# Four projection chunks in flight at the head instead of two, on two more PSUM banks

### What is the reference?

```python
def reference(x, ctx, ...):              # x, ctx: (32, 128, 1024) float32, four batches for each core
    # 1  attention of layer 0: unprojected, softmax(norm(x) ctx^T) ctx
    x = x + tanh(g_xattn[0]) * attend(layernorm(x), ctx)
    # 2  eight low-rank experts of rank 16, mixed by a softmax router
    x = x + tanh(g_ffn[0]) * 2 * sum_h(8 * softmax(n Wr^T + br)[h] * (n A[h]^T) B[h]^T)   # n = layernorm(x)
    # 3  attention of layer 1, with projections
    K = ctx Wk^T + bk ; Q = layernorm(x) Wq^T + bq
    x = x + tanh(g_xattn[1]) * softmax(Q K^T / 32) ctx
    # 4  quantized gate, up and down products (512 inner channels)
    x = x + tanh(g_ffn[1]) * quant_ffn(layernorm(x))
```

### What was edited?

Four K^T chunks run side by side at the head: each block `ctxT.k` that lands feeds four units where it fed two. Their sums lie in the two banks of `kg`, in `single[1]` and in half of `double[1]`; the first half of four weight chunks is loaded and split early, and the second half of each goes into the same place of `w_parts`, once its first half has been read (`half_done`). Both fillers between the units are gone (the sixteen ahead of the first unit stay, on another bank). The order of the first third of the steps is new on every engine, x.0 is loaded in the middle of ctx^T, and from `project.48` on TensorE's order is as before. The diff, cut to its core:

```diff
@@ -24,53 +24,55 @@
 SCHEDULE = {
     "tensor": """
-project.0-1 project.8-9 warm.0 project.2 project.10 project.3 warm.1 project.11 project.4-7 project.12-15 turn1.0
-scores0.0 project.16-17 turn_probs0.0 project.18-22 pv0.0 turn1.1 project.23 scores0.1 project.24-27 turn2.0
-project.28 low.0 project.29-30 turn_probs0.1 project.31-38 turn_low.0 project.39-42 lora.0 pv0.1 project.43-46 turn1.2
...
+project.0 project.8 project.1 project.9 project.16-17 project.2 project.10 project.18 project.24-26 project.3
+project.11 project.19 turn1.0 project.27 project.4-6 scores0.0 project.7 project.12-13 turn_probs0.0 project.14-15
+project.20 pv0.0 project.21-23 project.28-33 turn2.0 project.34 low.0 project.35-36 turn1.1 project.37-39 scores0.1
+turn_low.0 project.40-41 turn_probs0.1 lora.0 project.42 pv0.1 project.43-45 turn1.2 project.46 scores0.2 turn2.1
...
     "vector": """
-ctxT.0 first.0 ctxT.1 first.2 first.1 ctxT.2-3 first.3 ctxT.4-7 stats1.0 norm1.0 weights.2 bias.0 project.7 scores0.0
-stats1.1 norm1.1 small.0 turn_probs0.0 weights.3 pv0.0 project.15 norm2.0 weights.4 scores0.1 stats1.2 project.23
...
+ctxT.0 first.0 first.2 ctxT.1 first.4 ctxT.2 first.6 stats1.0 ctxT.3 norm1.0 ctxT.4 first.1 ctxT.5-6 first.3 bias.0
+ctxT.7 first.5 scores0.0 small.0 turn_probs0.0 project.7 first.7 pv0.0 stats1.1 weights.4 norm2.0 project.15
...
     "scalar": """
-ctxT.0 first.0 ctxT.1 first.2 first.1 ctxT.2-3 first.3 ctxT.4-7 project.7 weights.2 turn1.0 ctx.0 project.15 scores0.0
...
+ctxT.0 first.0 first.2 ctxT.1 first.4 ctxT.2-3 first.6 first.1 ctxT.4 first.3 ctxT.5-6 turn1.0 ctxT.7 first.5 ctx.0
+first.7 scores0.0 small.0 project.7 turn_probs0.0 weights.4 split_up.0 mean2.0 project.15 project.23 project.31
...
     "sync": """
-ctxT.0 first.0 ctxT.1 first.2 first.1 ctxT.2-3 first.3 ctxT.4-7 x.0 bias.0 w.2 ctx.0 x.1 small.0 w.3 x.2 ctx.1 w.4
...
+ctxT.0 first.0 first.2 ctxT.1 first.4 ctxT.2 first.6 ctxT.3 x.0 ctxT.4-5 first.1 ctxT.6-7 first.3 bias.0 first.5
+first.7 ctx.0 small.0 w.4 x.1 up.0 ctx.1 down.0 w.5 ctx.2 x.2-3 ii.0 w.6-8 ctx.3 w.9-12 row.0 w.13 row.1 w.14-15 row.2
...
 
+        HEAD = 4
+        head_raw = [w_raw[:, n // NH, n % NH * HALF:(n % NH + 1) * HALF] for n in (0, 4, 1, 5, 2, 0, 3, 1)]
+        head_bank = [kg[:, 0, :], kg[:, 1, :], single[1][:, :], double[1][:, 0, :]]
+
+        def k_bank(i):
+
+            return head_bank[i] if i < HEAD else kg[:, i % 2, :]
+
+        def w_tile(parts, i, k):
+
+            if i < HEAD:
+                return parts[:, i // 2, i % 2 * 4 + k % 4, :]
+            return parts[:, i % 2, k, :]
+
+        def head_part(parts, i):
+
+            return parts[:, i // 2, i % 2 * 4:i % 2 * 4 + 4, :].rearrange("p k m -> p (k m)")
+
+
...
         w_hi_done, w_lo_done, chunk_done = event("w_hi_done"), event("w_lo_done"), event("chunk_done")
...
@@ -315,13 +337,12 @@
         @block.sync
         def _(sp):
             def load_chunk(i):
-                if i >= RAW:
-
-                    if i < RAW + 2:
-                        for h in range(NH):
-                            sp.wait_ge(first_lo[NH * (i - RAW) + h], 1)
-                    else:
-                        sp.wait_ge(w_lo_done.sem, w_lo_done.at(i - RAW - 2))
+                if i < HEAD + RAW:
+
+                    for n in ((4, 6), (1, 3), (5, 7))[i - HEAD]:
+                        sp.wait_ge(first_lo[n], 1)
+                else:
+                    sp.wait_ge(w_lo_done.sem, w_lo_done.at(i - RAW - HEAD))
                 sp.dma_start(w_raw[:, i % RAW, :], w_chunks[i if i < KD else KD + g_part(i)[0]].rearrange("p k m -> p (k m)")).then_inc(w_loaded[i % RAW], 16)
                 i, h = divmod(n, NH)
-                sp.dma_start(w_raw[:, i, h * HALF:(h + 1) * HALF], w_chunks[i].rearrange("p (h k) m -> h p (k m)", h=NH)[h]).then_inc(first_loaded[n], 16)
+                if n in (5, 7):
+
+                    sp.wait_ge(first_lo[n - 5], 1)
+                sp.dma_start(head_raw[n], w_chunks[i].rearrange("p (h k) m -> h p (k m)", h=NH)[h]).then_inc(first_loaded[n], 16)
...
@@ -465,8 +489,9 @@
             def upper_first(n):
                 i, h = divmod(n, NH)
                 act.wait_ge(first_loaded[n], 16)
-                nc.scalar.activation(w_hi[:, i, 4 * h:4 * h + 4, :].rearrange("p k m -> p (k m)"), w_raw[:, i, h * HALF:(h + 1) * HALF],
-                                     ACT.Copy).then_inc(first_hi[n], 1)
+                if h == 1:
+                    act.wait_ge(half_done.sem, half_done.at(i))
+                nc.scalar.activation(head_part(w_hi, i), head_raw[n], ACT.Copy).then_inc(first_hi[n], 1)
 
...
                 act.wait_ge(w_loaded[i % RAW], 16 * chunk_load(i))
-                act.wait_ge(chunk_done.sem, chunk_done.at(i - 2))
+                if i < HEAD + 2:
+                    act.wait_ge(chunk_done.sem, chunk_done.at(2 * (i - HEAD) + 1))
+                else:
+                    act.wait_ge(chunk_done.sem, chunk_done.at(i - 2))
                 nc.scalar.activation(w_hi[:, i % 2, :, :].rearrange("p k m -> p (k m)"), w_raw[:, i % RAW, :],
...
@@ -615,7 +643,7 @@
             pe.wait_ge(ones_ready, 1)
             def warm(count):
                 for _ in range(count):
-                    nc.tensor.matmul(single[1][:, 0:P], ones[:, :], ones[:, :], start=True, stop=True)
+                    nc.tensor.matmul(double[0][:, 0, 0:P], ones[:, :], ones[:, :], start=True, stop=True)
 
             warm(WARM)
             pe.wait_ge(ident_ready, 1)
@@ -625,22 +653,24 @@
 
                 i, k = divmod(unit, KD)
 
-                if i <= 1 and k % 4 == 0:
+                if i < HEAD and k % 4 == 0:
                     pe.wait_ge(first_hi[NH * i + k // 4], 1)
                 if k == 0:
-                    if i > 1:
-                        pe.wait_ge(w_lo_done.sem, w_lo_done.at(i - 2))
-
-                    if 2 <= i < KD + 2:
+                    if i >= HEAD:
+                        pe.wait_ge(w_lo_done.sem, w_lo_done.at(i - HEAD))
+
+                    if HEAD <= i < HEAD + 2:
+                        pe.wait_ge(kT_lo_done.sem, kT_lo_done.at(i - HEAD))
+                    elif HEAD + 2 <= i < KD + 2:
                         pe.wait_ge(kT_lo_done.sem, kT_lo_done.at(i - 2))
                     elif i >= KD + 2:
                         pe.wait_ge(gT_done.sem, gT_done.at(i - KD - 2))
-                if i <= 1:
+                if i == 0:
                     pe.wait_ge(ctxT_hi_done.sem, ctxT_hi_done.at(k))
                 if i == KD:
                     pe.wait_ge(kT_lo_done.sem, kT_lo_done.at(k))
                 if i < KD:
-                    bank, of_hi, of_lo = kg[:, i % 2, :], ctxT_hi[:, k, :], ctxT_lo[:, k, :]
+                    bank, of_hi, of_lo = k_bank(i), ctxT_hi[:, k, :], ctxT_lo[:, k, :]
                 else:
                     _, first, last = g_part(i)
                     bank = kg[:, i % 2, 0:(last - first) * PTOK]
@@ -649,15 +679,17 @@
                         bank = bank.rearrange("p (n t) -> p n t", n=PAIRS)
                     else:
                         of_hi, of_lo = kT_hi[:, first, k, :], kT_lo[:, first, k, :]
-                nc.tensor.matmul(bank, w_hi[:, i % 2, k, :], of_hi, start=(k == 0), stop=False)
-                if i <= 1:
+                nc.tensor.matmul(bank, w_tile(w_hi, i, k), of_hi, start=(k == 0), stop=False)
+                if i == 0:
                     pe.wait_ge(ctxT_lo_done.sem, ctxT_lo_done.at(k))
-                nc.tensor.matmul(bank, w_hi[:, i % 2, k, :], of_lo, start=False, stop=False)
-                if i <= 1 and k % 4 == 0:
+                nc.tensor.matmul(bank, w_tile(w_hi, i, k), of_lo, start=False, stop=False)
+                if i < HEAD and k % 4 == 0:
                     pe.wait_ge(first_lo[NH * i + k // 4], 1)
-                ins = nc.tensor.matmul(bank, w_lo[:, i % 2, k, :], of_hi, start=False, stop=(k == KD - 1))
+                ins = nc.tensor.matmul(bank, w_tile(w_lo, i, k), of_hi, start=False, stop=(k == KD - 1))
                 if k == KD - 1:
                     ins.then_inc(chunk_done.sem, 1)
+                elif i < HEAD and k == 3:
+                    ins.then_inc(half_done.sem, 1)
 
@@ -666,7 +698,10 @@
 
             def turn1(b):
                 pe.wait_ge(xn1_ready.sem, xn1_ready.at(b))
-                if b >= 2:
+                if b == 1:
+
+                    pe.wait_ge(kT_lo_done.sem, kT_lo_done.at(HEAD - 1))
+                elif b >= 2:
 
                     pe.wait_ge(x2_done.sem, x2_done.at(b - 2))
```

More of the change, by code:

```diff
@@ L26 @@
     "tensor": """
-project.0-1 project.8-9 warm.0 project.2 project.10 project.3 warm.1 project.11 project.4-7 project.12-15 turn1.0
-scores0.0 project.16-17 turn_probs0.0 project.18-22 pv0.0 turn1.1 project.23 scores0.1 project.24-27 turn2.0
-project.28 low.0 project.29-30 turn_probs0.1 project.31-38 turn_low.0 project.39-42 lora.0 pv0.1 project.43-46 turn1.2
-project.47 scores0.2 turn2.1 project.48 low.1 project.49-53 turn_probs0.2 turn_low.1 project.54-55 lora.1 pv0.2
```

(71 more changed lines are left out.)

### Where does the old version spend its time?

The page is one execution under the profiler, slowest core; times in us unless marked ns, Lnnn a source line. Parts: engine busy times, 40 slices in busy tenths (PEclk is TensorE's granted clock), DMA queues, the critical chain, the costliest instruction groups (busy, mean ns, idle before and its releaser), DMA issues.

```text
span 192.8 us, 3057 instructions; the slowest of 8 cores (190.5 to 192.8 us)
## 1 busy us (share of the span) xinstructions
PE 177.8 (92%) x1172; PEld 150.0 (78%) x1172; DVE 131.3 (68%) x224; ACT 110.8 (57%) x194; POOL 54.5 (28%) x65
## 2 busy tenths in 40 slices
PE   7499999999999999999999999999999987887780
PEld 7378788898889878999999999999999763444330
DVE  0369567767784684764656545549999478999864
ACT  4265471575358419615366556466598869777530
POOL 2000160114007813000015000114060236978490
PEclk9969999999999999999999999999999999999998
DMA  6898999761630069256698697999000000020025
GB/s 91 210 316 280 279 277 312 289 247 14 262 111 0 3 123 202 92 121 208 236 141 222 98 204 161 250 249 309 9 2 2 3 0 0 2 109 3 0 112 214
DMA packets 12590, 27.76 MB, mean 144 GB/s; under 512 B 1696, under 2 KB 4768, under 8 KB 12576
## 3 DMA queue, kind: packets, MB, share of 16 engines
q1 hardware_dynamic: 9968, 24.43, 41.6%
q0 software_dynamic: 2608, 3.15, 11.0%
HBM read 28.62 MB, written 2.10 MB: 159 GB/s over the span
## 4 chain that ended last, share of the span: by engine, by line
PE 79%; DVE 11%; DMA 4%; ACT 3%; issue 1%; POOL 1%; SPq 0%; DVEq 0%
PE kg L652 15%; PE kg L658 15%; PE kg L655 15%; PE single L717 4%; PE single L684 4%; PE double L800 4%; DMA w_raw<-in_w_chunks_dram 4%; PE double L664 3%; PE double L758 3%; DVE sm L992 3%; DVE kT_room L1000 2%; PE double L696 2%; PE single L664 2%; PE double L698 2%; PE double L697 2%; PE double L826 2%
## 5 line engine op out<-in xcount | busy, mean ns | idle before, releaser
L652 PE MATMUL kg<-kT_parts,w_parts 128*128 128x256 f32 x128 | 37.2, 291 | 0.0
L658 PE MATMUL kg<-kT_parts,w_parts 128*128 128x256 f32 x128 | 36.2, 283 | 0.0
L655 PE MATMUL kg<-kT_parts,w_parts 128*128 128x256 f32 x128 | 36.2, 283 | 0.0
L854 DVE TENSOR_TENSOR w_parts<-w_raw,w_parts 128x1024 fp32r<-128x1024 f32 x22 | 28.2, 1281 | 11.4 <-ACT w_parts L490 11.3
L652 PE MATMUL kg<-ctxT_parts,w_parts 128*128 128x512 f32 x64 | 27.0, 423 | 2.8 <-ACT w_parts L468 2.8
L658 PE MATMUL kg<-ctxT_parts,w_parts 128*128 128x512 f32 x64 | 25.7, 401 | 0.0
L655 PE MATMUL kg<-ctxT_parts,w_parts 128*128 128x512 f32 x64 | 25.6, 400 | 0.0
L490 ACT ACTIVATE w_parts<-w_raw 128x1024 fp32r<-128x1024 f32 x22 | 23.2, 1053 | 4.1 <-PE kg L658 3.9
L401 POOL TENSOR_SCALAR var_eps<-sq_sum 128x1 f32<-128x1 f32 x12 | 2.8, 237 | 79.2 <-ACT deviations L552 79.1
L655 PEld LDWEIGHTS kg<-kT_parts,w_parts 128*128 128x128 f32 x128 | 24.5, 191 | 0.2
L652 PEld LDWEIGHTS kg<-kT_parts,w_parts 128*128 128x128 f32 x128 | 24.5, 191 | 0.2
(11 more groups left out here) (195 smaller groups left out, 373.4 us busy)
## 6 DMA issues: line engine op xcount, KB each, us to landing
w_raw<-in_w_chunks_dram SPq DMA_DIRECT2D x22, 512.0 KB, 6.8
ctxT_raw<-in_ctx_T_dram SPq DMA_DIRECT2D x8, 256.0 KB, 8.3
xs<-in_x_dram SPq DMA_DIRECT2D x4, 512.0 KB, 14.0
ctx_raw<-in_ctx_dram SPq DMA_DIRECT2D x4, 512.0 KB, 8.1
out_dram<-xs SPq DMA_DIRECT2D x8, 256.0 KB, 2.1
w_raw<-in_w_chunks_dram SPq DMA_DIRECT2D x4, 256.0 KB, 8.0
ctx_raw<-in_w_gate_T_dram POOLq DMA_DIRECT2D x1, 1024.0 KB, 11.6
wuT<-in_w_up_T_dram POOLq DMA_DIRECT2D x1, 1024.0 KB, 21.1
```

The costliest lines, as they stand in the source:

```text
L652: nc.tensor.matmul(bank, w_hi[:, i % 2, k, :], of_hi, start=(k == 0), stop=False)
L655: nc.tensor.matmul(bank, w_hi[:, i % 2, k, :], of_lo, start=False, stop=False)
L658: ins = nc.tensor.matmul(bank, w_lo[:, i % 2, k, :], of_hi, start=False, stop=(k == KD - 1))
L854: nc.vector.tensor_tensor(w_lo[:, i % 2, :, :].rearrange("p k m -> p (k m)"), w_raw[:, i % RAW, :], w_hi[:, i % 2, :, :].rearrange("p k m ...
```

### How fast was the old version?

| what | value |
|---|---|
| time, median of 3 (lowest to highest) | 194.2 us (193.31 to 195.77) |
| profiled execution: its own time, its span | 194.77 us, 192.8 us (cores 190.5 to 192.8) |
| busy, TensorE / VectorE / ScalarE / GpSimd | 177.8 / 131.3 / 110.8 / 54.5 us |
| chain that ended last | PE 79%, DVE 11%, DMA 4%, ACT 3% |
| DMA | 27.76 MB, mean 144 GB/s |

### What did the forecast say?

The prediction took TensorE to bound the kernel where the change acts; fillers 1.14 us, scores' wait 0.3 us and start 0.1 us summed to a 1.5 us gain, hence 192.7 us, 8 times in 10 between 191.2 and 195.0 us.

### Did it help?

Run time went down by 1.2%.

| what | before | after |
|---|---|---|
| time, median (lowest to highest) | 194.14 us (193.31 to 195.77) | 192.24 us (192.01 to 192.29) |
| ratio, 95% interval | | 0.988 (0.984 to 0.993) |
| profiled execution: its own time, its span | 194.77, 192.8 us | 192.29, 190.3 us |
| spans of the eight cores | 190.5 to 192.8 us | 189.1 to 190.3 us |
| busy, TensorE / VectorE / ScalarE / GpSimd | 177.8 / 131.3 / 110.8 / 54.5 us | 177.6 / 131.7 / 110.9 / 56.3 us |

The kernel is 1.9 us faster, where 1.5 us was forecast. A second comparison, beside the first four experiments, gave 192.54 us against 194.01 us, a ratio of 0.993 (0.990 to 0.996); so the two ratios put the gain at 2.3 and 1.4 us (their intervals together at 0.9 to 3.1 us), and 1.5 us lies in it.

A forecast was written before the change was run, and what follows sets the result against it.

The forecast's parts named there:

- its largest term: Between the units at the head: removing the two fillers was to save 1.14 us.
- its second: At the scores of batch 0: their wait for their copy was to be filled by four units, saving 0.3 us.
- Behind 13.72 us nothing starves, and four chunks can't feed TensorE better.: From 13.72 to about 23 us: 36 matmuls (8.3 us) and two fillers fill TensorE's time, so two chunks already feed it.
- The fillers are worth 1.14 us.: Between the units at the head: the two fillers, 0.70 and 0.44 us, go and save 1.14 us.
- The scores' wait is worth 0.3 us.: At the scores of batch 0: four units now stand in their wait for their copy, saving 0.3 us.
- The loss of clock at the start stays.: From 9.01 to 13.72 us: twelve matmuls take 4.7 us instead of 2.8 us, mostly the clock; only 0.1 us gained.
- What could have made it slower.: ScalarE reaches second halves and ctxT.4 to 7 late, small steps wait: some 3 us of stalls less 1.5 us, 195.7 us.
- The gain reaches the end.: Behind the head: order unchanged and engines' work otherwise the same, so the whole 1.5 us should reach the kernel's end.

The follow-up runs named there:

- the first four experiments: Against the kernel before: two chunks without fillers, ratio 1.001; two chunks reordered, 1.046; four chunks with the fillers, 0.996; the changed kernel again, 0.993.

### Why was the prediction right in size and wrong in its main reading?

The forecast was 192.7 us, a gain of 1.5 us; the kernel took 192.24 us against 194.14 us, and 192.54 us against 194.01 us in a second comparison. What the four chunks do was misread, and that the sum came out is in part luck: its largest term was 0.24 us too large, its second 0.2 us too small, and the largest was won only because four chunks do feed TensorE better, which the forecast denied.

**The main cause, as measured.** In every order tried, the gain came only with four chunks in flight. Leaving the fillers out with two chunks changed nothing (194.2 us against 194.0 us); with four chunks it took 193.0 us down to 192.5 us, and the mean span of a core by 0.76 us. Four chunks with the fillers kept are already 0.4% faster than the kernel before, 0.5 us in the mean span of a core. And two chunks without fillers, with x loaded early and the wait ahead of the scores filled, took 195.4 us, slower than before. The traces show what differs behind the twelfth matmul of the units. With four chunks the next 36 and the turn of batch 0 among them took 9.05 to 9.10 us on all sixteen cores traced, which is back to back (36 at 0.2275 us are 8.19 us, the turn 0.87 us). With two chunks and no fillers the 36 alone took 8.23 to 9.00 us, waiting for freshly split blocks of ctx^T, and another 0.5 us on the mean went into the waits behind them. Four chunks give every block of ctx^T twice the matmuls, and they keep two other chunks going while the first two are drained. This lets x be loaded in the middle of ctx^T and lets steps of batch 0 be spread among units that are ready; that part is read from the orders and the traces, and neither the early load nor the spreading was run alone.

**"Behind 13.72 us nothing starves, and four chunks can't feed TensorE better."** This is the step that failed. The count behind it was sound: 36 matmuls at 0.23 us and two fillers fill the time to 23 us. But it was a count with the fillers in. That nothing waits in a trace doesn't say how much room there is. The inputs were just in time: x of batch 0 was normalized 0.3 to 0.7 us before TensorE turned it on six of the eight cores. With two chunks, taking 0.9 us of filler out made it late by 0.5 us on the worst core. Behind it stood a second limit, the bank of the first chunk (0.5 to 0.8 us on three of eight cores).

**The fillers are worth 1.14 us.** Mis-sized. The 1.14 us was read on the one core whose clock was at half when the first filler began. At full clock the pair takes 0.9 us (six cores of the kernel before take 9.1 us from the twelfth to the 48th matmul, 36 at 0.2275 us being 8.2 us). What leaving them out gave with four chunks is 0.5 us in the time and 0.76 us in the mean span.

**The scores' wait is worth 0.3 us.** Right mechanism, too small. The idle time in the list of waits was 0.25 us, but in the chain the turn and the scores of batch 0 took from 23.09 to 26.27 us, 3.18 us, and apart from each other they take 0.87 and 1.78 us in the changed kernel: 0.5 us less. What the other 0.25 us is, the list of waits doesn't show, and no run separates it.

**The loss of clock at the start stays.** It neither stayed in place nor went away. The start of the first unit was forecast to stay at 9.01 us; on the same core it was 7.69 us after, while the mean of the cores hardly moved, from 7.56 to 7.47 us. In the kernel before core 5 waited 2.78 us for its first weights and ran at a granted clock of 0.50 from 11 to 14 us; the other seven cores ran at 1.00. In two traces of the changed kernel all sixteen cores ran at 1.00 from 8 to 24 us, and so did the eight of two chunks without fillers. But with the fillers put back one core of eight, behind a wait of 2.28 us, was at 0.56, and in three of the ten timed executions of the changed kernel one or two cores had a mean granted clock of 0.985 to 0.991 over the span, and one of them was the slowest core (192.8 to 193.4 us, where five others took 191.96 to 192.23 us). Where in the span these lost it isn't recorded. So the loss comes and goes from one execution to the next. The Trainium skill, "TensorE: Matmul & The Clock Gate", section "Wait — 56ns, not 53.3ns?", gives 426.7 ns from start to start for 512 columns at 1.2 GHz, and 215.7 ns at 2.4 GHz. At half clock the trace agrees (0.43 us); at full clock it shows 0.2275 us here, with three fp32r matmuls a unit on changing weights, and that is the number to count with.

**What could have made it slower.** It was said that ScalarE, in order behind the end of each first half chunk, might reach the later blocks of ctx^T too late. It did stand still for that, 5.2 us, but this cost nothing. The waits of ScalarE from 8 to 30 us on core 5 of the changed kernel (waiter, what ended the wait, total, times, longest):

```profile
ACT w_parts L494 <- PE kg L688: 5.2, 1, 5.2
ACT w_parts L494 <- DMA w_raw<-in_w_chunks_dram: 2.0, 2, 1.0
```

The first wait is 5.2 to 5.4 us on all sixteen cores of the two traces, and eleven of them show no late block behind it. What made a block of ctx^T late, by 0.1 to 0.2 us, was the last wait of the second line, for the load of the second chunk's second half: it was 0.8 to 1.0 us on just the five cores with a late block (two in one trace, three in the other), and at most 0.5 us on the eleven others. So the order of ScalarE's steps was a risk, as said, but by a load that lands late and not by the end of a half chunk.

**The gain reaches the end.** Right. The last matmul of G^T is 1.9 us earlier on the mean of the cores, and the time is 1.9 us lower. Part of that is this pair of executions. On the three cores before that lost neither clock nor time to a stray wait, the way from the twelfth matmul of the units to the last of G^T took 132.5 to 132.8 us; on six cores after it took 131.1 us. That is 1.4 to 1.7 us, of which the fillers are 0.9 us and the turn and scores of batch 0 some 0.5 us. The other five cores before had lost 0.5 to 1.3 us more, and over the timed executions of the second comparison the mean span of a core fell by 1.25 us.

Left open: of the 0.5 us in the mean span by which four chunks with fillers beat the kernel before, the filled wait of the scores accounts for about as much by the traces, but it wasn't run alone. With two chunks it was filled only in the run of 195.4 us, together with the early load of x, so its worth there isn't separated either; and no order of two chunks better than the ones tried is ruled out.

### What carries over to other kernels?

A trace in which the bounding engine never waits shows that its inputs are in time, not how early they are: before you count the removal of filler as a gain, look up when each input of the next steps was ready, on every core. Here a filler was worth taking out only together with what gives the other work more room, twice the matmuls for each loaded block and two more banks to be drained in peace. Where the metric is the slowest of eight cores and the cores start up to 3 us apart, read stage times from all of them.

### What did the runs show of the hardware?

**A tiny VectorE operation behind a GpSimd one.** With two chunks in flight, x loaded early and the first chunk drained late, scaling a 128x8 tile took 2.31 us on every core; with two chunks and only the fillers left out it took 0.16 to 0.17 us. On core 7 a GpSimd subtraction of 128x1024 ran over the same time:

```profile
24.31 2.43 POOL L415 TENSOR_TENSOR ctx_parts<-ctx_raw,ctx_parts 128x1024 fp32r<-128x1024 f32 x1 [9.27 <-ACT ctx_parts L485]
24.46 2.31 DVE L866 TENSOR_SCALAR bq_col<-bq_col 128x8 f32<-128x8 f32 x1
```

Both end within 0.03 us of each other (26.74 and 26.77 us). The Trainium skill, "SBUF — State Buffer", section "SBUF: two separate sides", says that GpSimd and a VectorE operation in a two-port mode, or with two SBUF inputs, share a port pair which the one that starts first holds for its whole instruction, and that the other "fully blocks". The trace agrees in that the operation that started 0.15 us later took 2.1 us more than alone; which mode it ran in, the trace doesn't show. It stood in the chain that drained the first chunk, and was part of the 4.7 us for which TensorE waited.

**The clock and the length of a wait.** A wait of 2.27 us ahead of the first unit left core 6 of the kernel before at 1.00; one of 2.28 us inside the first units, with the fillers put back, was followed by 0.56 over three microseconds; and one of 1.85 us behind the 24th matmul of the units, with two chunks and x loaded early, was followed by 0.73 and 0.70 over the next two stretches of three microseconds. The length of a single wait doesn't decide it in these traces.
